# x loaded as it lies; x1 and its second layer norm gathered by perm through HBM scratch; row-tiled scores

## What was changed

x is loaded as it lies, in seven loads, and ctx in three, all issued at the start. The transposes of x and their copies to SBUF fall away. The first layer norm's subtract and multiply move from VectorE to GpSimd. The scores of the two batches are separate matmuls over 64 rows of the array each, alternating, into one score bank for each batch; both banks are written after both exps of the pair before. x1 and xn2 are transposed into two banks, copied out together by ScalarE, and written to a scratch in HBM (two halves of 1024 rows); GpSimd gathers them from there by perm, four gathers of 8 KB rows for each half, the first half's in steps 12 to 15 of attention, the second half's after the scatter of the second result. Buffers of xn, kqv, probs, pn and x1 become more. Cut to its core:

```diff
-        xt = sb("xt", [P, NT, ROWS])
-        x_rows = sb("x_rows", [P, 4, N])
-        xn2_t = sb("xn2_t", [P, NT, ROWS])
+        x_all = sb("x_all", [P, PAIRS, N])
+        ctx_all = sb("ctx_all", [P, PAIRS, M])
+        ffn_in = sb("ffn_in", [P, HALVES, NT, 2, HR])
+        scratch = [nc.dram_tensor(f"scratch{h}", (N, 2 * HR), F32, kind="Internal").ap() for h in range(HALVES)]
...
+        X_LOADS = [(0, 1), (1, 2), (2, 4), (4, 6), (6, 8), (8, 12), (12, 16)]
+        CTX_LOADS = [(0, 2), (2, 8), (8, 16)]
...
         @block.sync
+            for q in range(PAIRS):
+                h, j = q // PPH, q % PPH
+                sp.wait_ge(s_turn_sb, q + 1)
+                for k in range(2):
+                    to = scratch[h][:, k * HR + j * P:k * HR + (j + 1) * P]
+                    sp.dma_start(to.rearrange("(t p) r -> p t r", p=P), turned[q % 3][:, k, :, :])\
+                      .then_inc(s_kept[q % 3], 16)
         @block.gpsimd
+            def gather(h, t):
+                for slot in range(3):
+                    last = max(q for q in range((h + 1) * PPH) if q % 3 == slot)
+                    pool.wait_ge(s_kept[slot], 32 * (last // 3 + 1))
+                pool.wait_ge(s_index, CHUNKS)
+                pool.indirect_dma_start(
+                    ffn_in[:, h, t, :, :].rearrange("p k r -> p (k r)"), None, scratch[h],
+                    bass.IndirectOffsetOnAxis(ap=out_index[:, 0, t:t + 1].bitcast(U32), axis=0)).then_inc(s_rows[h][t], 16)
+            def step(i):
                 normalise(i, 0)
                 normalise(i, 1)
+                rstd_2(i - 2)
+                layernorm_2(i - 2)
+                if i + 2 in (0, 1):
+                    rstd_1(i + 2, i + 3)
+                elif has(i + 2) and i % 2 == 0:
+                    rstd_1(i + 2, i + 4)
+                layernorm_1(i + 2)
+                if 12 <= i < 12 + NT:
+                    gather(0, i - 12)
+            for i in range(-4, PAIRS + 2):
+                step(i)
+            scatter(0)
+            scatter(1)
+            for t in range(NT):
+                gather(1, t)
+            for k in range(2, TILES):
+                scatter(k)
         @block.tensor
+            def scores(q):
+                if has(q):
+                    pe.wait_ge(s_xn, q + 1)
+                    pe.wait_ge(s_kqv_sb, q + 1)
+                    if q >= 1:
+                        pe.wait_ge(s_exp, 2 * q)
+                    for t in range(NT):
+                        for b in range(2):
+                            last = pe.matmul(score_bank[b][:, t * M:(t + 1) * M], xn[q % 4][half_of(b), t * P:(t + 1) * P],
+                                             kqv[q % 3][half_of(b), 0:M], start=True, stop=True)
                     last.then_inc(s_score, 1)
...
+            def step(i):
+                scores(i)
+                probs_transposes(i - 1, 0)
+                probs_transposes(i - 1, 1)
+                skip(i - 1)
+                keys_values(i + 2)
+                attention(i - 1)
+                turn(i - 3)
...
+            for k in range(NT, TILES):
+                up_unit(2 * k)
+                up_unit(2 * k + 1)
+                down_tile(k - 1)
+            down_tile(TILES - 1)
         @block.scalar
+            def step(i):
+                store_turned(act, copy, i - 4)
+                store_kqv(i + 1)
+                store_pt(act, copy, i - 1, 0)
                 exps(i, 0)
                 exps(i, 1)
         @block.vector
+            def step(i):
+                maximum(i, 0)
+                maximum(i, 1)
+                store_pt(dve, dve.tensor_copy, i - 1, 1)
+                x1_stats(i - 2)
+                inverse(i, 0)
+                x1_aggregate(i - 2)
+                inverse(i, 1)
+                residual(i - 1)
+                x_stats(i + 4)
```

More of the change, by code:

```diff
@@ L72, in build_block @@
[L72 to L81, removed]
@@ new lines, in build_block @@
+        ctx_all = sb("ctx_all", [P, PAIRS, M])
+        ffn_in = sb("ffn_in", [P, HALVES, NT, 2, HR])
+        xn = [sb(f"xn{k}", [P, N]) for k in range(4)]
+        kqv = [sb(f"kqv{k}", [P, 2 * P]) for k in range(3)]
+        probs = [[sb(f"probs{k}_{b}", [P, NT, M]) for b in range(2)] for k in range(2)]
+        pn = [[sb(f"pn{k}_{b}", [P, NT, M]) for b in range(2)] for k in range(2)]
+        probs_t = [[sb(f"probs_t{k}_{b}", [P, N]) for b in range(2)] for k in range(2)]
+        x1 = [sb(f"x1_{k}", [P, N]) for k in range(3)]
@@ new lines, in build_block @@
+        xn2 = [sb(f"xn2_{k}", [P, N]) for k in range(2)]
+        turned = [sb(f"turned{k}", [P, 2, NT, P]) for k in range(3)]
+        hidden = [sb(f"hidden{k}", [P, 2, CH]) for k in range(4)]
+        neg_max = sb("neg_max", [P, PAIRS, 2, NT])
+        sums = sb("sums", [P, PAIRS, 2, NT])
+        inv_sum = sb("inv_sum", [P, PAIRS, 2, NT])
+        bn1 = sb("bn1", [P, PAIRS, 6])
+        bn2 = sb("bn2", [P, PAIRS, 6])
+        stats1 = sb("stats1", [P, PAIRS, 2])
+        stats2 = sb("stats2", [P, PAIRS, 2])
@@ L93, in build_block @@
+        var1 = sb("var1", [P, PAIRS])
+        var2 = sb("var2", [P, PAIRS])
+        rstd1 = sb("rstd1", [P, PAIRS])
+        rstd2 = sb("rstd2", [P, PAIRS])
+        minus_half = sb("minus_half", [P, 2])
+        eps = sb("eps", [P, 2])
         ident = sb("ident", [P, P])
@@ L137, in build_block @@
         s_wvs_sb = sem("wv_wskip_ready")
[L138 to L144, removed]
+        s_down_sb = sem("down_scaled")
+        s_bn1 = sem("bn1_done")
         s_st1 = sem("stats1_done")
@@ L157, in build_block @@
         s_pt = sem("probs_transposed")
-        s_pt_sb = [sem(f"probs_t_stored{h}") for h in range(2)]
+        s_pt_sb = [sem(f"probs_t_stored{b}") for b in range(2)]
         s_skip = sem("skip_done")
@@ L161, in build_block @@
         s_x1 = sem("x1_ready")
-        s_bn2a = sem("bn2_done")
+        s_bn2 = sem("bn2_done")
         s_st2 = sem("stats2_done")
         s_var2 = sem("var2_done")
-        s_neg = sem("neg_mean2_ready")
-        s_rstd2 = sem("rstd2_ready")
+        s_rstd2 = sem("rstd2_done")
         s_xn2 = sem("xn2_ready")
[L168 to L171, removed]
+        s_turn = sem("x1_xn2_transposed")
+        s_turn_sb = sem("x1_xn2_transposed_stored")
+        s_kept = [sem(f"scratch_written{k}") for k in range(3)]
+        s_rows = [[sem(f"gathered{h}_{t}") for t in range(NT)] for h in range(HALVES)]
         s_upmm = sem("up_multiplied")
@@ L178, in build_block, with group_of @@
         block = es.enter_context(nc.Block())
[L180 to L187, removed]
         def has(q):
             return 0 <= q < PAIRS
[L193 to L205, removed]
+        def group_of(loads, q):
+            return next(k for k, (a, z) in enumerate(loads) if a <= q < z)
@@ L207, in store_probs_t, with half_of, wide_of, ffn_tile @@
+        def half_of(b):
+            return slice(b * C, (b + 1) * C)
+        def wide_of(n):
+            if n < 2 * NT:
+                return wide[n % 2]
+            return wide[(2, 0, 1)[(n - 2 * NT) % 3]]
+        def ffn_tile(k):
+            c, t = k // NT, k % NT
+            h, at = c // (CHUNKS // HALVES), (c % (CHUNKS // HALVES)) * CH
+            return c, t, h, slice(at, at + CH)
+        def store_pt(engine, copy, q, b):
             if has(q):
-                engine.wait_ge(s_pt, 2 * q + h + 1)
@@ L217, in store_x1_t @@
             if has(q):
[L218 to L225, removed]
+                engine.wait_ge(s_turn, q + 1)
+                if q >= 3:
+                    engine.wait_ge(s_kept[q % 3], 32 * (q // 3))
@@ L241, in step @@
[L241 to L252, removed]
@@ L254, in _, with load_x, load_ctx @@
-            pipeline(step, PAIRS + 3)
+            def load_x(k):
+                a, z = X_LOADS[k]
+                sp.dma_start(x_all[:, a:z, :], x[a * P:z * P, :].rearrange("(q p) n -> p q n", p=P)).then_inc(s_x[k], 16)
+            def load_ctx(k):
+                a, z = CTX_LOADS[k]
+                sp.dma_start(ctx_all[:, a:z, :], ctx[a * P:z * P, :].rearrange("(q p) m -> p q m", p=P))\
+                  .then_inc(s_ctx[k], 16)
+            load_x(0)
+            load_ctx(0)
+            load_x(1)
@@ L345, in _ @@
+            for k in range(2, TILES):
+                scatter(k)
+            pool.wait_ge(s_out, 16 * TILES)
         @block.tensor
         def _(pe):
-            pe.wait_ge(s_ident, 2)
-            pe.wait_ge(s_wkq, 48)
-            pe.matmul(kqv_bank[:, 0:C], wk_sb[:, :, :].rearrange("o b c -> o (b c)"), wq_sb[:, :],
-                      start=True, stop=True).then_inc(s_wkq_mm, 1)
-            def warm(count):
-                for _ in range(count):
-                    pe.matmul(xn2_bank[:, 0:P], ident[:, :], ident[:, :], start=True, stop=True)
@@ L359, in _ @@
-            warm(WARM_UP)
-            def transposes(to, of):
-                for t in range(NT):
-                    last = pe.transpose(to[:, t * P:(t + 1) * P], of(t), ident[:, :])
```

(308 more changed lines are left out.)

414 lines of the change are left out of this document (85 added, 329 removed).

## The computation

```python
def xattn(x, ctx):                        # x normalised, per batch: 64 channels x 512
    q = einsum('oc,bcn->bon', Wq, x)
    k = einsum('oc,bcm->bom', Wk, ctx)
    v = einsum('oc,bcm->bom', Wv, ctx)
    attention = softmax(einsum('bcn,bcm->bnm', q, k) / 8, axis=-1)
    return einsum('oc,bcn->bon', Wskip, x) + einsum('bnm,bcm->bcn', attention, v)

def ffn(x):                               # 2048 rows of 512 = 16 heads x 32
    t = x.reshape(2048, 512)[:, perm].reshape(2048, 16, 32)
    t = gelu(einsum('bhd,hdm->bhm', t, up))          # up: 16 x 32 x 128
    return einsum('bhm,hmd->bhd', t, down).reshape(2048, 512)[:, argsort(perm)]

x = x + tanh(g_xattn) * xattn(layernorm(x), ctx)
x = x + tanh(g_ffn) * ffn(layernorm(x))
```

## The kernel as it stood

| what | value |
|---|---|
| time, median of 3 runs | 167.04 us (166.13 to 167.21) |
| time of the profiled execution | 167.29 us |
| its span in the profile | 165.5 us |
| TensorE busy | 151.2 us (91%) |
| ScalarE, VectorE, GpSimd busy | 122.6, 102.2, 95.2 us |
| mean granted TensorE clock | 0.966 of full speed |
| five steps of attention, 61 to 93 us: TensorE, VectorE, ScalarE, GpSimd busy | 32.00, 27.13, 28.14, 22.08 us |
| median landing of a gather of x's first 512 rows, of its other rows | 4.2, 6.3 us |
| bytes moved in most slices of the last 40 us | 127 GB/s |

### Profiler output for the unedited kernel

How to read it: one execution, slowest core, us unless ns; L and a number is a source line. 1 busy time by engine, 2 the same in 40 slices (tenths; PEclk the granted TensorE clock), 3 DMA queues, 4 the chain that set the end, 5 groups by cost and what they waited for, 6 DMA issues and landing times.

```text
span 165.5 us, 3001 instructions
## 1 busy us (share of the span) xinstructions
PE 151.2 (91%) x886; PEld 89.7 (54%) x886; DVE 102.2 (62%) x214; ACT 122.6 (74%) x400; POOL 95.2 (58%) x161
## 2 busy tenths in 40 slices
PE   1949799999999999999999999999999999999940
PEld 1838566677686596595685686774433232322200
DVE  3024469879888897897898798794454413222330
ACT  3116496988988988989889889879664786987920
POOL 4606586675776866857757766766408344344260
PEclk9985899999999999999999999999999999999995
DMA  1731986000000000000000000000000323313331
GB/s 24 208 146 42 314 318 199 20 2 16 18 0 16 22 0 16 20 0 16 18 2 20 15 1 0 0 6 0 0 2 38 140 82 127 127 67 127 127 127 63
DMA packets 7552, 10.27 MB, mean 62 GB/s; under 512 B 3568, under 2 KB 5616, under 8 KB 7536
## 3 DMA queue, kind: packets, MB, share of 16 engines
q0 software_dynamic: 2176, 8.39, 13.9%
q1 hardware_dynamic: 5200, 1.66, 4.0%
q10 hardware_dynamic: 160, 0.03, 0.1%
HBM read 5.88 MB, written 4.19 MB: 61 GB/s over the span
## 4 chain that ended last, share of the span: by engine, by line
PE 85%; POOL 4%; DMA 4%; DVE 2%; ACT 2%; issue 1%; DVEq 0%
PE wide L379 16%; PE wide L498 14%; PE wide L509 9%; PE wide L363 9%; PE wide L392 9%; PE wide L440 9%; PE wide L430 8%; PE wide L407 6%; DMA xt<-in_x_head,perm_sb 3%; PE wide L420 3%; PE wide L422 2%; POOL xt L268 2%; POOL out L339 1%; DMA perm_sb<-in_perm 1%; ACT probs L596 1%
## 5 line engine op out<-in xcount | busy, mean ns | idle before, releaser
L596 ACT ACTIVATE probs<-wide,neg_max 128x128 f32<-128x128 f32 x128 | 45.2, 370 | 14.1 <-DVE neg_max L690 14.1
L292 POOL TENSOR_TENSOR pn<-probs,inv_sum 128x512 f32<-128x512 f32 x32 | 33.4, 1044 | 17.7 <-DVE inv_sum L696 17.7
L657 ACT ACTIVATE hidden<-wide 128x1024 f32<-128x1024 f32 x32 | 31.6, 1023 | 9.9 <-PE wide L498 9.0
L379 PE MATMUL wide<-kq,xn 128*128 128x256 f32 x128 | 33.8, 389 | 1.4 <-ACT probs L596 1.1
L339 POOL DMA_INDIRECT out<-xt,out_index x16 | 15.5, 968 | 19.7 <-DVE xt L778 19.6
L596 ACT ACTIVATION_READ_ACCUMULATOR probs<-wide,neg_max 128x1 f32 x128 | 26.7, 208 | 0.0
L778 DVE TENSOR_TENSOR xt<-wide,xt 128x512 f32<-128x512 f32 x16 | 11.1, 692 | 23.4 <-PE wide L509 23.4
L379 PEld LDWEIGHTS wide<-kq,xn 128*128 128x128 f32 x128 | 22.5, 196 | 4.5 <-issue 1.3
L690 DVE TENSOR_REDUCE neg_max<-wide 128x4 f32<-128x512 f32 x32 | 21.9, 684 | 4.9 <-PE wide L379 4.9
L723 DVE TENSOR_SCALAR xn<-x_rows,stats,rstd 128x512 f32<-128x512 f32 x16 | 18.6, 1166 | 9.9 <-POOL rstd L283 9.3
L498 PE MATMUL wide<-xn_t,up_sb 32*128 32x512 f32 x128 | 24.6, 636 | 0.1
(11 more groups left out here) (60 smaller groups left out, 201.5 us busy)
## 6 DMA issues: line engine op xcount, KB each, us to landing
ctx_stage<-in_ctx SPq DMA_DIRECT2D x16, 64.0 KB, 1.7
up_sb<-in_up SPq DMA_DIRECT2D x1, 256.0 KB, 4.5
down_sb<-in_down SPq DMA_DIRECT2D x1, 256.0 KB, 6.0
out<-xt,out_index POOLq DMA_INDIRECT x16, 2.7
xt<-in_x_head,perm_sb POOLq DMA_INDIRECT x4, 4.2
xt<-in_x_rest,perm_sb POOLq DMA_INDIRECT x4, 6.3
wk_sb<-in_wk ACTq DMA_DIRECT2D x2, 16.0 KB, 2.0
wv_raw<-in_wv_t SPq DMA_DIRECT2D x2, 16.0 KB, 2.6
```

The lines of the kernel that those rows point to most:

```text
L292: pool.tensor_tensor(pn[h][:, :, :], probs[h][:, :, :], inv_sum[h][:, :].unsqueeze(2).to_broadcast([P, 4, M]), ALU.mult).then_inc(s_pn, 1)
L379: last = pe.matmul(score_bank[h][:, j * 2 * M:(j + 1) * 2 * M], xn[s][:, t * P:(t + 1) * P], kq[s][:, :, :].rearrange("c b m -> c (b m)"), ...
L596: last = act.activation(probs[h][:, g, :], score_bank[h][:, g * M:(g + 1) * M], ACT.Exp, bias=neg_max[h][:, g:g + 1], accum_out=sums[h][:, ...
L657: act.activation(hidden[u % 4][:, :, :], up_banks(c, u)[:, :, :], ACT.Gelu).then_inc(s_gelu, 1)
```

## On the chip

Run time went up by 11.0%.

The changed kernel took 185.87 us (median of 4 runs, 184.14 to 187.66) where the kernel before took 167.12 us: 1.110 times as long (95% interval 1.104 to 1.115). The ratio leaves out the changed kernel's slowest run, 187.66 us, which fell in the slow state. The profiled execution took 185.15 us, with a span of 183.3 us.

The account below looks back on a forecast made before the run. The prediction took TensorE to bound attention before, and a loop of scores, exps and VectorE work after. From 167 us it took 12 for the steps and 8 for the start, and added 1 for gathers: 148 us, range 141 to 157.

Parts of the forecast that it names:

- The way to slower that was named: Attention loop stays at 6.4 us, second half's 4 MB take some 33 us, TensorE waits: about 172 us; chance of slower 0.04.
- The step time of the loop, 5.6 us: Attention: scores wait for the previous pair's exps, with VectorE's work between; 0.8 us less a step, 12 us over fifteen steps.
- Its work was put at 5.2 us: TensorE in attention: without transposes of x and with faster scores it needs some 5.2 us a step, down from 6.38.
- The scores, put at 1.0 to 1.3 us: Attention scores: two matmuls on separate array halves run side by side, 1.0 to 1.3 us a step instead of about 1.65.
- The start, 8 us: Kernel start: first scores near 9 us instead of 16.32, and the pair after no longer lags; about 8 us saved in all.
- The gathers in the last four steps, 1 us: Attention steps 12 to 15: GpSimd's gathers cost perhaps 1 us.
- The feed-forward part, some 50 us: From 115.09 us to the end: keeps its some 50 us, the second half's round trip hidden behind the first half's tiles.

## Review

### Why the prediction was wrong

The prediction said 148 us (141 to 157), and the kernel took 185.87 us instead of 167.12.

**The main cause.** The change runs both layer norms on GpSimd as subtract-multiply, and this form takes 2.08 us for 128x512 there, against 0.77 us for add-multiply. GpSimd's work for one pair is then 2.04 us (two normalisations of the probabilities) + 0.19 + 0.56 (variance and root of the second norm) + 2.08 + 0.46 (half of the 0.19 + 0.72 us that serve two pairs) + 2.08 = 7.4 us, and with its hand-overs a step took 7.6 us, where TensorE had set 6.38 before. With only the word subtract changed to add in both places (the result is then wrong, the work is the same), the operations took 0.77 us, the step 5.45 us and the kernel 154.54 us: the form costs 31.3 us of the 185.87, more than the whole loss of 18.8 us. The same word, changed the other way in the kernel before, made its one such operation go from 0.77 to 2.08 us and the time from 166.96 to 180.97 us. The two runs show that it is the arithmetic operation, and not where the operands lie or what runs beside it; why GpSimd is slower at it is not shown.

The Trainium skill, in "GPSIMD Engine Reference", section 3.1, gives 768 ns as the modelled best case and 769 ns as measured for 512 elements on GpSimd. The add-multiply of 0.77 us agrees with it; the subtract-multiply takes 2.7 times that best case, so the measured time of the form at hand decides.

**The step that failed.** The prediction held that once TensorE has less to do, what bounds is a loop: scores, exps and VectorE's work between them, 5.6 us a step. TensorE and that loop were summed, but GpSimd's queue never was, though the diff moves one 128x512 operation a pair onto it. GpSimd's only term in the sum was "perhaps 1 us" for the gathers. The runs showed that queue as what set the step, 7.6 us. With the 0.77 us that the kernel before shows for each layer norm the sum would have been about 4.8 us a step, below the loop, and the range would have held, as the 154.54 us with add show. But the diff also drops the negated mean and changes add to subtract, so that row did not price the new operation. An unpriced form on an engine with 4.8 of 5.6 us to do should have been a rival, and was none. The way to slower that was named, a loop at 6.4 us a step together with late gathers, was not what happened.

**The step time of the loop, 5.6 us.** With add in place of subtract it measured 5.45 us, but not for the reason given, so that the near hit is luck: TensorE was busy for all of 16.36 us in three steps. Its work was put at 5.2 us and is 5.45; the loop by itself, hidden behind it, needs no more than that. The scores, put at 1.0 to 1.3 us, took 1.09 us, where the kernel before spent about 1.65 us a step on as many columns. The two halves of the array do work side by side: in the trace of that run their matmuls start in pairs, 7 ns apart, a pair every 0.11 us.

**The start, 8 us.** First scores were put near 9 us, after 16.32 in the kernel before, and came at 12.3 us, with add at 11.2. The load of the weights wv and wskip (64 KB), issued at 1.95 us among the large loads of x and ctx, landed only after 6.1 us (with add 5.0), and the first keys and values wait for the scaled weights. Then the scores of the first two pairs took 2.03 and 2.08 us, with add too, against 1.09 later, though the granted clock is given as 1.00 there; why is not shown. With add, the scores of the fourth pair start at 29.05 us, against 32.72 in the kernel before: 3.7 us of the 8 have come. This is a large part of the difference between 148 and 154.5 us.

**The gathers in the last four steps, 1 us.** With add these steps took 24.9 us from their first scores to the first feed-forward matmul, against 4 x 5.45 = 21.8 us, and the kernel before took 24.9 us there too (90.17 to 115.09 us). The chain lies on GpSimd's queue in this stretch, and two issues of gathers, 1.22 and 1.10 us, stand in it.

**The feed-forward part, some 50 us.** It measured 50.4 us, as before. The second half's pass through HBM did hide behind the first half's tiles: of the feed-forward matmuls in the changed kernel, none is listed as waiting for a gather.

### What to carry to other kernels

When a change moves work to another engine, add up that engine's whole step as well, and price each operation by a row with the same engine, shape and arithmetic operation: one that differs only in add or subtract was off by a factor of 2.7 here. A small helper such as a negated mean, 0.19 us, may be there because it buys the fast form. A kernel that negates both means and adds was not run; by these rows it would put 4.8 + 2 x 0.19 = 5.2 us a step on GpSimd, an estimate, still under TensorE's 5.45. A low busy share is no slack when what the next pair starts with stands behind the longer operation in the same queue: in the kernel before, 1.31 us more on GpSimd, which was busy for 69% of the stretch, came through as 0.99 us a step.

### What the runs showed of the hardware

- GpSimd's time for subtract-multiply hardly varies: 2.07 to 2.08 us for all 32 in the changed kernel, in stretches with a DMA share of 0.16 as of 0.86, and 2.08 us for all 16 in the kernel before with subtract. With the first layer norm back on VectorE the median stayed at 2.08 us, and the longest took 2.27.
- In the run with the first layer norm on VectorE, that layer norm on 128x512 took 0.52 us where it began 0.10 us before GpSimd's normalisation of the probabilities, and the pair of normalisations then took 2.44 us instead of 2.04; where GpSimd had begun 0.08 us earlier, VectorE's took 1.25 us. The Trainium skill says in "SBUF — State Buffer", section "Who interferes with whom", that when VectorE runs in a two-port mode, whoever issues first holds the port pair that it shares with GpSimd for the whole instruction, and the other is blocked. These two rows agree with that; no run shows which mode VectorE was in.
- In the changed kernel TensorE's granted clock was 1.00 in one stretch of two steps and 0.89 in the next, and both took 15.2 us: with GpSimd setting the step, the lower clock cost nothing. In the second stretch it was 0.51 from 85.7 to 88.5 us, the lower of its two levels, and TensorE had stood idle from 81.6 to 83.7 us; in the first it had stood idle from 66.4 to 68.4 us, and the clock stayed at 1.00. The windows (us; busy us of TensorE, weight loads, VectorE, ScalarE, GpSimd, with instructions; granted clock, DMA share, GB/s):

```profile
63.30:78.50 15.20, 11.61 (x86) 7.47 (x85) 8.70 (x21) 9.37 (x40) 14.59 (x15) 1.00 0.30 88
78.50:93.70 15.20, 13.06 (x86) 8.32 (x85) 8.76 (x21) 9.13 (x39) 14.59 (x15) 0.89 0.16 48
```
